# A fused attention and FP4 feed-forward layer on eight cores: weight part 0 loaded and quantised earlier, fifteen more identity transposes, reordered work lists

### Which function is being tuned?

```
scale = max(max(|block|) / 6, 1e-12)
q = grid[searchsorted(mid, |block / scale|)] * sign(block) * scale
h = silu(xq @ wq_gate.T) * (xq @ wq_up.T)
out = hq @ wq_down.T
```

### Which lines change?

- SP: the load of weight part 0 is issued second instead of fourth, right behind x of tile 0. Nearly all later loads change places. Ahead of `g` and `by_head`, `tables(1)` (384 KB) goes out and `turned(4)`, `turned(1)`, `turned(2)`, `load(3)` (128 KB each) and `down(0)` (352 KB) come in.
- DVE: `largest(0)`, `reciprocal(0)`, `inverse(0)` and the three steps of x of tile 0 come ahead of the statistics of tiles 1 and 2. `difference(0)` moves between `reciprocal(1)` and `inverse(1)`.
- POOL: `divide(0)` comes ahead of `first_rstd` of tiles 1 and 2; `x_low_part(0)` ahead of `rescale(1)`.
- ACT: `magnitude(0)` ahead of `normalise(1)`, `centre_v(0)` ahead of `magnitude(1)`, `xq_high_part(0)` and `x_high_part(0)` ahead of `centre_v(1)`.
- PE: WAKE is 50 instead of 44. A new `keep_awake(n)` issues n identity transposes into bank 5, six behind `centre_qkvg(1)` and three behind `qkvg_rest_of(0)`. `turn(1)`, `turn_x(0)` and `qkvg_rest_of(0)` come ahead of `turn_rest(0)`, and `qkvg_rest_of(1)` ahead of `centre_qkvg(2)`.
- A few neighbours change places in `first_step()`. No computation of the result is added or removed.

```diff
@@ SP
                 load(0)
+                load_gate_up(0)
+                load(1)
                 load(2)
-                load(1)
-                load_gate_up(0)
                 load_gate_up(1)
                 load_qk()
                 load_gate_up(2)
+                load_turned(4)
                 load_v()
-                load_tables(1)
+                load(7)
+                load_down(0)
+                load_turned(1)
                 load_turned(0)
-                load(7)
+                load(3)
+                load_turned(2)
+                load_by_head()
                 load_g()
-                load_by_head()
+                load(6)
+                load(4)
+                load_turned(3)
+                load_out()
                 load_gains()
                 load_tables(0)
...
+                load(5)
                 load_rest_of_tables()
...
@@ POOL
                 first_rstd(0, slice(0, 1))
                 x_size(0)
+                divide(0)
                 first_rstd(1, slice(1, TILES_FIRST))
                 size(0)
-                divide(0)
                 x_divide(0)
+                size(1)
                 divide(1)
                 rescale(0)
                 divide(2)
-                size(1)
+                x_low_part(0)
                 rescale(1)
-                x_low_part(0)
+                x_divide(1)
                 size(2)
-                x_divide(1)
                 rescale(2)
...
@@ DVE
                 first_stats(0)
+                x_largest(0)
+                largest(0)
+                reciprocal(0)
+                x_reciprocal(0)
+                inverse(0)
+                x_inverse(0)
                 first_stats(1)
                 first_stats(2)
-                x_largest(0)
-                x_reciprocal(0)
-                largest(0)
-                reciprocal(0)
-                x_inverse(0)
-                inverse(0)
+                largest(1)
+                reciprocal(1)
+                difference(0)
+                inverse(1)
                 x_largest(1)
-                largest(1)
-                x_reciprocal(1)
-                reciprocal(1)
-                inverse(1)
-                difference(0)
                 to_grid(0)
                 largest(2)
+                reciprocal(2)
                 x_difference(0)
-                reciprocal(2)
+                x_reciprocal(1)
                 x_to_grid(0)
                 inverse(2)
+                x_rescale(0)
                 difference(1)
-                x_rescale(0)
                 to_grid(1)
...
@@ ACT
                 normalise(0)
+                magnitude(0)
                 normalise(1)
-                magnitude(0)
                 x_magnitude(0)
                 qkvg_high_part(0)
                 average_v(0)
+                centre_v(0)
                 magnitude(1)
                 qkvg_high_part(1)
-                centre_v(0)
                 high_part(0)
                 average_v(1)
+                xq_high_part(0)
+                x_high_part(0)
                 centre_v(1)
+                low_part(0)
                 high_part(1)
-                low_part(0)
-                x_high_part(0)
-                xq_high_part(0)
                 magnitude(2)
...
@@ PE
+            def keep_awake(n):
+
+                for _ in range(n):
+                    pe.transpose(bank[SPARE_BANK][:, 0:P], ident[:], ident[:])
+
...
                 wake()
                 centre_qkvg(0)
                 centre_qkvg(1)
+                keep_awake(6)
                 turn(0)
-                turn_rest(0)
                 turn(1)
                 turn_x(0)
+                qkvg_rest_of(0)
+                keep_awake(3)
+                turn_rest(0)
+                qkvg_rest_of(1)
                 centre_qkvg(2)
-                qkvg_rest_of(0)
                 turn_rest(1)
-                qkvg_rest_of(1)
                 centre_qkvg(3)
                 turn(2)
+                turn(3)
                 qkvg_rest_of(2)
-                turn(3)
                 project_qk(0)
...
-WAKE = 44
+WAKE = 50
+SPARE_BANK = 5
```

More of the change, by code:

```diff
@@ L664, in first_step @@
                 rescale(3)
+                size(4)
                 gate_gain(0)
                 x_low_part(2)
-                size(4)
                 h_divide(0)
                 rope_sum(1)
-                x_size(2)
                 rescale(4)
@@ L674, in first_step @@
                 root(0)
+                x_size(2)
                 y_gains(0)
                 x_low_part(3)
+                shift(3)
                 z_sum(0)
-                shift(3)
+                out_low_parts()
                 gate_gain(1)
-                out_low_parts()
             def second_step():
@@ L997, in start @@
                 rope_cosines(0)
-                x_rescale(1)
                 largest(4)
                 reciprocal(4)
+                x_rescale(1)
+                inverse(4)
             def first_step():
-                inverse(4)
                 difference(3)
@@ L1034, in first_step @@
                 mask_first(1)
+                h_reciprocal(1)
+                rope_sines(2)
+                h_inverse(1)
                 xq_low_part(2)
-                rope_sines(2)
-                h_reciprocal(1)
-                h_inverse(1)
             def second_step():
@@ L1355, in start @@
                 average_v(0)
+                centre_v(0)
                 magnitude(1)
                 qkvg_high_part(1)
-                centre_v(0)
                 high_part(0)
                 average_v(1)
+                xq_high_part(0)
+                x_high_part(0)
                 centre_v(1)
+                low_part(0)
                 high_part(1)
-                low_part(0)
-                x_high_part(0)
-                xq_high_part(0)
                 magnitude(2)
-                qkvg_low_part(0)
                 low_part(1)
                 qkvg_high_part(2)
+                qkvg_low_part(0)
                 qkvg_low_part(1)
-                high_part(2)
-                normalise(2)
                 qkvg_high_part(3)
-                high_part(3)
                 x_magnitude(1)
                 qkvg_low_part(2)
+                high_part(2)
+                high_part(3)
                 low_part(2)
+                x_high_part(1)
                 low_part(3)
                 high_part(4)
+                x_mean(3)
+                normalise(2)
                 low_part(4)
                 low_part(5)
-                x_high_part(1)
                 magnitude(3)
-                x_mean(3)
                 silu_gates(0)
@@ L1393, in start @@
                 copy_y(0)
+                out_high_parts()
                 low_part(6)
                 h_magnitude(0)
+                x_high_part(3)
+                x_variance(3)
                 square_y(0)
-                x_high_part(3)
             def first_step():
-                double(3)
                 high_part(7)
-                x_variance(3)
                 silu_gates(1)
                 copy_keys(1)
+                x_magnitude(2)
+                low_part(7)
                 double(4)
+                gate_and_values(1)
+                high_part(8)
+                low_part(8)
+                high_part(9)
                 h_again(0)
[L1408 to L1413, removed]
                 low_part(9)
@@ L1801, in first_step @@
                 score(0)
+                turn(6)
                 project_qk(1)
-                turn(6)
                 attend(0)
@@ L1807, in first_step @@
                 gate_up(0, 1, gu_c_ready)
+                turn(7)
+                gate_up(1, 1, gu_b_ready)
                 turn_y(0)
-                gate_up(1, 1, gu_b_ready)
-                turn(7)
                 gate_up(2, 1, gu_a_ready)
                 turn_qk(1)
+                turn_rest(7)
                 project_vg(1)
-                turn_rest(7)
                 turn(8)
```

31 lines of the change are left out of this document (11 added, 20 removed).

### What did one profiled run look like?

One profiled execution on the slowest core, in us unless ns is written; L12 is line 12 of the kernel. 1 busy time (PEld: TensorE's weight loads), 2 busy tenths in 40 slices (PEclk: granted clock), 3 DMA queues, 4 the chain that ended last, 5 costly groups with the idle time before them and its releaser, 6 DMA issues.

```text
span 141.1 us, 3039 instructions; the slowest of 8 cores (137.9 to 141.1 us)
## 1 busy us (share of the span) xinstructions
PE 129.9 (92%) x1148; PEld 109.9 (78%) x1148; DVE 120.0 (85%) x258; ACT 78.6 (56%) x200; POOL 95.4 (68%) x113
## 2 busy tenths in 40 slices
PE   0996779999999999999999999999999999998792
PEld 0993268797788887888888888898888888886691
DVE  0288989499989879999898999889988988999881
ACT  4204895977786887627473845665553705265140
POOL 1459789488999896993777497569738853477500
PEclk9999977999999999999999999999999999999999
DMA  3799999995000000001000100010001001000002
GB/s 98 159 258 336 290 341 341 318 261 200 30 0 2 5 0 5 0 0 37 5 0 0 42 0 0 0 44 0 0 9 35 0 0 40 2 0 30 12 0 74
DMA packets 6030, 10.48 MB, mean 74 GB/s; under 512 B 640, under 2 KB 4352, under 8 KB 5888
## 3 DMA queue, kind: packets, MB, share of 16 engines
q1 hardware_dynamic: 5872, 10.23, 23.7%
q10 hardware_dynamic: 144, 0.07, 0.2%
HBM read 9.24 MB, written 1.05 MB: 73 GB/s over the span
## 4 chain that ended last, share of the span: by engine, by line
PE 69%; DVE 12%; DMA 8%; SPq 5%; ACT 2%; issue 2%; DVEq 0%
PE banks L1503 11%; PE banks L1505 11%; PE banks L1504 10%; DMA by_head<-const_by_head_dram 8%; PE banks L1509 6%; PE banks L1510 4%; PE banks L1589 4%; PE banks L1606 2%; PE banks L1574 2%; PE banks L1755 2%; PE banks L1677 2%; PE banks L1722 2%; SPq L430 1%; PE banks L1648 1%; PE banks L1643 1%
## 5 line engine op out<-in xcount | busy, mean ns | idle before, releaser
L1503 PE MATMUL banks<-w_gu_hi,xqT_hi 128*128 128x512 f32 (+1 forms) x48 | 18.8, 392 | 0.3 <-ACT yT L1253 0.3
L1505 PE MATMUL banks<-w_gu_hi,xqT_lo 128*128 128x512 f32 (+1 forms) x48 | 18.0, 375 | 0.0
L1504 PE MATMUL banks<-w_gu_lo,xqT_hi 128*128 128x512 f32 (+1 forms) x48 | 17.9, 372 | 0.0
L606 POOL TENSOR_TENSOR h_quot<-h,h_inv 128x704 f32<-128x704 f32 x7 | 9.7, 1392 | 11.8 <-DVE h_inv L881 11.6
L593 POOL TENSOR_TENSOR qk<-qk_cos,qk_sin 128x512 f32<-128x512 f32 x8 | 11.1, 1392 | 4.5 <-DVE qk_cos L853 4.5
L1503 PE MATMUL banks<-w_qkvg_hi,xT_hi 128*128 128x512 f32 x32 | 13.5, 420 | 0.0
L618 POOL TENSOR_TENSOR rstd<-var_eps,power 128x9 f32<-128x9 f32 x7 | 12.8, 1827 | 0.5
L1505 PE MATMUL banks<-w_qkvg_hi,xT_lo 128*128 128x512 f32 x32 | 12.6, 394 | 0.0
L1504 PE MATMUL banks<-w_qkvg_lo,xT_hi 128*128 128x512 f32 x32 | 12.5, 391 | 0.0
L1509 PE MATMUL banks<-w_dn_both,hT_hi 128*128 128x256 f32 x42 | 11.5, 297 | 0.0
L1515 PE MATMUL banks<-ident 128*128 128x128 f32 x44 | 7.6, 356 | 3.8 <-DMA ident<-const_ident_dram 3.8
(11 more groups left out here) (172 smaller groups left out, 413.0 us busy)
## 6 DMA issues: line engine op xcount, KB each, us to landing
waves<-const_waves_dram SPq DMA_DIRECT2D x1, 2304.0 KB, 15.8
x_in<-in_x_dram SPq DMA_DIRECT2D x8, 128.0 KB, 10.4
raw<-in_w_gu_dram SPq DMA_DIRECT2D x2, 512.0 KB, 9.2
xT_in<-in_xT_dram SPq DMA_DIRECT2D x8, 128.0 KB, 9.7
out_dram<-y_out SPq DMA_DIRECT2D x8, 128.0 KB, 1.8
waves<-const_waves_dram SPq DMA_DIRECT2D x2, 384.0 KB, 11.9
raw<-in_w_down_dram SPq DMA_DIRECT2D x2, 352.0 KB, 10.9
w_qkg<-in_w_qkg_dram SPq DMA_DIRECT2D x1, 512.0 KB, 9.5
```

Source lines behind the costliest of these rows:

```text
L606: pool.tensor_tensor(blocks(h_quot[:]), blocks(h[:]), spread(h_inv[:]), ALU.mult).then_inc(h_divided, 1)
L1503: pe.matmul(out, hi[:, k], w_hi[:, k], start=start, stop=False)
L1504: pe.matmul(out, hi[:, k], w_lo[:, k], start=False, stop=False)
L1505: return pe.matmul(out, lo[:, k], w_hi[:, k], start=False, stop=stop)
```

### How long did it take before?

| | |
|---|---|
| median of 3 runs | 142.82 us (142.59 to 143.28) |
| profiled execution, its own time | 142.86 us |
| its span, on core 7, the slowest | 141.1 us |
| spans of the eight cores | 137.9 to 141.1 us |
| PE busy on core 7 | 129.9 us (92% of the span) |
| DVE, POOL, ACT busy on core 7 | 120.0, 95.4, 78.6 us |

### What did the forecast say?

The slowest core bounds the kernel, by when it starts `project_qk(0)`: 24.4 instead of 25.56 on core 7, so slow cores meet at a span of about 140.1; plus 1.76 around it gives 141.9 us (140.8 to 143.7).

### Faster or slower?

The edit saved 1.4% of the run time.

The changed kernel takes 141.09 us (median of 4 runs, 140.91 to 141.40); the kernel before takes 142.99 us beside it (4 runs, 142.59 to 143.28). The ratio is 0.9863, with a 95% interval of 0.9833 to 0.9892: 1.4% faster. These four runs of before lie high by chance: the 67 runs of the same kernel that stand beside the experiments have a mean of 142.64 us, the four runs after 141.12, and by these means the change is worth 1.5 us or 1.1%. Each experiment's ratio has its own runs of before beside it, so where experiments are compared with each other I use mean times. The profiled execution took 141.08 us with a span of 139.3, so 1.78 us lie around the span, as before (1.76).

A forecast was written before the change was run, and what follows sets the result against it.

The forecast's parts named there:

- The fall of the clock: Before `project_qk(0)` on core 7, the clock at 0.50 for 3.4 us after PE's waits costs 1.50 us.
- The added transposes: In the wake and PE's waits before `turn(0)` and `turn_rest(0)`: about no delay; without these waits 1.6 us.
- The row on which I rested this: Identity transposes in the wake: spacing falls from 0.182 to 0.106 us, taken as bringing the faster clock level themselves.
- POOL's list: Between `divide(0)` and `divide(1)`: 1.55 us plus 3.3 us of steps, so `divide(1)` at 14.05 instead of 13.37.
- the landing of part 0: Load issued second lands at 7.5 us instead of 8.60, so `divide(0)` starts at about 9.2 instead of 11.05.
- the landing of g: Ahead of `centre_qkvg(2)`: `g` lands at 21.1 at most, ACT is done at 20.2; 20.6 taken.
- what the unfallen cores lose: On cores that kept their clock, like core 1, `project_qk(0)` comes 0.75 us later, at 24.4; span 140.05.
- this gain is lost on POOL: `divide(0)` starts 1.85 us earlier, but steps moved behind it make `turn(0)` 0.7 later, at 17.7.
- not late: x of tile 0 doesn't delay PE behind `turn(0)`, as its last DVE steps now lie ahead of `difference(1)`.
- rival 1: The clock falls all the same on a slow core around `turn(0)` and `centre_qkvg(2)`: 142.8 to 143.4 us; chance 0.28.
- rival 2: Order of loads decides: `g` lands at 21.1 or later, PE stands still before its dense work: 143.7 us; chance 0.18.
- rival 3: Part 0 doesn't come sooner despite its new place, `turn(0)` at 18.8: 142.4 us; chance 0.08.

The follow-up runs named there:

- e2: The kernel before with the fifteen added transposes only, loads and lists as before: 141.38 us, 0.9912.
- e11: The changed kernel with the statistics of tiles 1 and 2 ahead of part 0 again, `size(1)` and `inverse(1)` also put back: 142.80 us, 1.0018.
- e3: The changed kernel with SP's old list of loads, new work lists and transposes kept: 143.47 us, 1.0053.
- e4: The kernel before with SP's new list of loads alone, no transposes added: 143.26 us, 1.0037.
- e5: The changed kernel with only part 0's load back in fourth place, behind x of tiles 2 and 1: 143.24 us, 1.0038.
- e1: The changed kernel without its fifteen added transposes, loads and lists as changed: 141.63 us, 0.9935.
- e10: The kernel before with the new list of loads and the fifteen transposes, work lists as before: 142.44 us, 0.9981.

### Why was the prediction right, and where not?

The prediction said 141.9 us (140.8 to 143.7), most likely faster; it is 141.09. The direction and its mechanism held, the gain was larger: 0.9 us forecast, 1.9 measured, or 1.5 by the mean of all runs of before, as the four of them beside the result lay high by luck.

**Held.** The fall of the clock sets the slow cores apart and costs 1.50 us: 1.45 over all runs. The slow cores lose it and all cores meet, spans within 0.5 us. The added transposes keep the faster level, and cost nothing (e2: 138.78 against 138.80). The row on which I rested this, the falling spacing in the wake, doesn't show it by itself, since the granted clock reads 1.00 in both stretches; e2 does. The trace decides here against the Trainium skill, "TensorE: Matmul & The Clock Gate", Part 4: PE-mode transpose, by which transpose-mode work doesn't count as busy for the clock as other work does: with nothing added but transposes, fallen cores went from 266 of 536 to 1 of 80. That these calls run in the mode that is meant there I take from their name, `pe.transpose`; the profile lists them as MATMUL. POOL's list came out as summed: `divide(1)` 4.90 us after `divide(0)` (4.85 predicted). From `turn(0)` to the end of `centre_v(1)` it took 2.45 (2.5), from `centre_qkvg(2)` to `project_qk(0)` 3.98 (3.8).

**Mis-sized: the landing of part 0.** I took 7.5 by interpolating between two loads, with 6.75 as the earliest time at which it helps. Issued at 1.17 us on core 7 it landed 3.4 us later, at 4.6, long before DVE could use it at 6.64. So `divide(0)` came at 8.37 instead of 9.2, `turn(0)` at 16.72 instead of 17.7, below its lower bound of 17.0, with the right spacing in between. Interpolating between two landings of the old order said little about a load issued second.

**Mis-sized: the landing of g.** I took 20.6 for `centre_qkvg(2)`, the middle between ACT's 20.2 and a bound of 21.1 for `g`. ACT's chain decided on six cores, at 19.31 on core 7; `g` was there at about 19.2 on the two where it decided. The two terms together put `project_qk(0)` at 24.4 instead of 23.29, the slow cores' span at 140.1 instead of 139.3, and the sum 0.8 too high. The measured time lies near the end of the range that I gave for part 0 landing by 6.75, `turn(0)` at 17.0 and `centre_qkvg(2)` at 19.5: 140.8.

**Mis-sized: what the unfallen cores lose.** I gave them 0.75; core 1 gained 0.5 instead and core 0 lost 1.2, on the mean they lost 0.22.

**Left out: what else hangs on an early part 0.** The step "this gain is lost on POOL" is right for `divide(1)`, and incomplete. e11 has a later `divide(0)`, an earlier `divide(1)`, and is 1.2% slower than the changed kernel: `magnitude(0)`, `difference(0)` and with them tile 0's x on DVE follow `divide(0)`, not `divide(1)`. In my sum x of tile 0 was "not late", which was so, but I didn't see that the new order was the reason.

**The rivals.** No core fell (rival 1, 0.28), though without transposes 11% would have. `g` was not late (rival 2), but with either list alone the kernel is no faster than before (e3, e4). Part 0 did land sooner (rival 3); e5 gives the time of that rival: not 142.4 but 1.0038 times before, because the later `turn(0)` lengthens the wait behind the six transposes and a third of the cores fall again. I had priced the delay and forgotten the clock.

**Open.** Why the new lists, without any transposes, have 11% of falls where the old ones have 71% with the same loads (e1, e4), was not taken apart further; that PE's turns and rests stand in one block now is the likeliest reason, and only argued. The order in `first_step()`, costed at nothing, was not tried by itself.

### What carries over to other kernels?

With eight cores the time is that of the unluckiest, and what happened to half of the cores here was in every one of 67 runs: count it over all cores and runs before choosing a mean core to reason about. A few throw-away transposes in a known wait of PE held the clock here at no cost, but not everywhere: in e5, with 2.26 us of wait left behind the six on core 5, a third of all cores fell. So shorten the wait as well as filling it. And orders of loads and of work fit each other: neither half of this change brought anything alone, so test a reordering whole, and follow a moved step through every engine that reads its result, not only through the list from which it was moved.

### What did the runs show of the hardware?

Identity transposes hold TensorE's clock (e2: 1 of 80 cores fallen, 266 of 536 without them), and their spacing falls while nothing else runs on PE. The wake of the changed kernel on core 7 (stretch, its length, busy us of PE, x instructions, PEclk, then DMA):

```profile
4.00:6.00 2.00, 2.00 (x11) 1.00 0.89 167
10.00:12.00 2.00, 2.00 (x21) 1.00 0.91 307
```

0.182 us each, then 0.095. The granted clock reads 1.00 in both stretches; that the wider spacing is the 1.2 GHz level is my reading of the factor of 1.9, which no row confirms. What I had not expected: by the same list, behind nearly the same wait (1.66 and 1.62 us in e10), one core fell to the 1.2 GHz level for 3.4 us and the other stayed at 2.4 GHz. What decides between them these rows don't show.
